# Four PSUM banks for a kernel's first setup products, fewer context copies ahead of the key products, more idle turns, and new orders

**Trace summary.** How to read it: one execution, slowest core, us unless ns; L and a number is a source line. 1 busy time by engine, 2 the same in 40 slices (tenths; PEclk the granted TensorE clock), 3 DMA queues, 4 the chain that set the end, 5 groups by cost and what they waited for, 6 DMA issues and landing times.

```text
span 1270.7 us, 25842 instructions
## 1 busy us (share of the span) xinstructions
PE 1242.9 (98%) x10007; PEld 1016.4 (80%) x10007; DVE 936.7 (74%) x1951; ACT 729.3 (57%) x1610; POOL 562.2 (44%) x685
## 2 busy tenths in 40 slices
PE   8999999999999999999999999999999999999998
PEld 7788887776788888888888888778887888888776
DVE  5889883788677777777777557687777777778763
ACT  4678887424555656655555534465555555556564
POOL 3554532015544543544544312544445454454552
PEclk8999999999999999999999999999999999999999
DMA  4632313010001000000000101000000001000000
GB/s 125 137 96 86 111 51 111 1 15 1 10 2 38 22 6 1 5 26 5 1 1 10 55 3 28 11 1 10 1 18 10 1 10 30 1 1 10 1 2 26
DMA packets 48475, 34.28 MB, mean 27 GB/s; under 512 B 22177, under 2 KB 45536, under 8 KB 48352
## 3 DMA queue, kind: packets, MB, share of 16 engines
q1 hardware_dynamic: 48304, 32.59, 9.3%
q10 hardware_dynamic: 48, 0.01, 0.0%
HBM read 23.26 MB, written 8.39 MB: 25 GB/s over the span
## 4 chain that ended last, share of the span: by engine, by line
PE 85%; DVE 7%; ACT 4%; POOL 2%; issue 1%; DMA 1%; ACTq 0%; SPq 0%; DVEq 0%
PE ps L919 10%; PE ps L853 10%; PE ps L879 9%; PE ps L981 8%; PE ps L992 8%; PE ps L863 7%; PE ps L941 6%; PE ps L821 6%; PE ps L926 5%; PE ps L804 3%; PE ps L1088 2%; PE ps L914 2%; PE ps L889 2%; DVE mx L1409 1%; PE ps L954 1%
## 5 line engine op out<-in xcount | busy, mean ns | idle before, releaser
L1617 POOL TENSOR_TENSOR rstd<-mv,halfneg 128x1 f32<-128x1 f32 x192 | 106.7, 558 | 377.4 <-DVE mv L1378 376.8
L853 PE MATMUL ps<-wk,tt 128*128 128x308 f32 x512 | 145.2, 424 | 1.1 <-issue 0.6
L981 PEld LDWEIGHTS ps<-tt,fc 128*128 128x128 f32 x1024 | 117.5, 192 | 9.8 <-ACT tt L1178 8.6
L1459 DVE TENSOR_TENSOR xt<-xt,ps 128x256 f32<-128x256 f32 x160 | 65.5, 412 | 80.7 <-PE ps L941 43.5
L981 PE MATMUL ps<-tt,fc 128*128 128x128 f32 x1024 | 122.9, 278 | 0.2 <-ACT tt L1178 0.2
L1178 ACT ACTIVATE tt<-ps,cols 128x128 f32<-128x128 f32 x192 | 76.9, 455 | 76.4 <-PE ps L804 76.1
L1420 DVE TENSOR_REDUCE mx<-pr 128x8 f32<-128x616 f32 x128 | 99.7, 780 | 27.2 <-ACT pr L1202 14.5
L853 PEld LDWEIGHTS ps<-wk,tt 128*128 128x128 f32 x512 | 92.6, 190 | 31.5 <-issue 3.7
L1209 ACT ACTIVATE pr<-ps 128x640 f32<-128x640 f32 x128 | 89.8, 708 | 48.6 <-PE ps L879 37.4
L1202 ACT ACTIVATE pr<-pr 128x616 f32<-128x616 f32 x128 | 91.3, 715 | 43.5 <-POOL pr L1656 23.6
L1656 POOL TENSOR_TENSOR front<-mx,front 128x616 f32<-128x616 f32 x64 | 80.0, 1249 | 80.2 <-DVE mx L1409 80.0
(11 more groups left out here) (220 smaller groups left out, 2892.7 us busy)
## 6 DMA issues: line engine op xcount, KB each, us to landing
out_dram<-xt SPq DMA_DIRECT2D x64, 128.0 KB, 1.8
xt<-in_x_dram SPq DMA_DIRECT2D x32, 128.0 KB, 2.1
xt<-out_dram SPq DMA_DIRECT2D x32, 128.0 KB, 2.2
fc<-in_L_xattn_fc_w_dram SPq DMA_DIRECT2D x2, 1024.0 KB, 5.8
wk<-in_L_xattn_wkv_dram SPq DMA_DIRECT2D x4, 512.0 KB, 4.3
front<-in_L_xattn_wkv_dram SPq DMA_DIRECT2D x4, 512.0 KB, 4.5
wo<-in_L_xattn_wo_dram SPq DMA_DIRECT2D x1, 1024.0 KB, 5.7
kb<-in_L_xattn_wq_dram SPq DMA_DIRECT2D x1, 1024.0 KB, 6.0
```

The lines of the kernel that those rows point to most:

```text
L853: last = mm(bank(lane, k)[:, SFROM[k]:SFROM[k] + HB * KEYS], t[:, lane, kc, :], wk[:, kc, b, h0:h0 + HB * KEYS], start=kc == 0, stop=kc == ...
L981: last = mm(bank(lane, c // 4)[:, c % 4 * P:(c % 4 + 1) * P], fc1[:, kc, c * P:(c + 1) * P], t[:, lane, kc, :], start=kc == 0, stop=kc == ...
L1617: p.tensor_tensor(rstd[:, n:n + 1], mv[:, n, 1:2], halfneg[:, :], ALU.pow).then_inc(done["rstd"], 1)
```

**Old kernel.**

| | before |
|---|---|
| median of 3 runs | 1270.13 us (1270.04 to 1271.54) |
| the profiled execution | 1272.37 us, span 1270.7 us |
| TensorE busy | 1242.9 us, 98% |
| VectorE busy | 936.7 us, 74% |
| ScalarE busy | 729.3 us, 57% |
| GpSimd busy | 562.2 us, 44% |
| mean granted TensorE clock | 0.995 |
| chain that ended last | PE 85%, DVE 7%, ACT 4%, POOL 2% |

**Computes.**

```python
# layer 0: attention with 8 heads of 32 on layernorm(x) and layernorm(ctx), then a state scan
x = x + mha(ln(x, g1, beta1), ln(ctx, g1, beta1), W_qkv, b_qkv, W_o, b_o)
U = (ln(x, g2, beta2) @ W_in.T + b_in) @ Bmat
s[t] = silu(s[t-1] @ A.T) + U[t]                 # 1024 steps, state of 64
x = x + s @ Cmat + (program_probs.mean(axis=1) @ W_prog.T + b_prog)[:, None, :]
# layer 1: 16 heads of 64, causal, kvp = ln(ctx) @ wkv + bkv
x = softmax(mask((ln(x) @ wq + bq) @ kp.T / 8)) @ vp @ wo + bo + x
# layer 2: 16 heads of 16 on the raw context, integer mask, layernorm after the residual
x = ln(masked_softmax(x, ctx, mask) @ Wo.T + bo + x)
# layer 3: 16 heads of 16 on ln(ctx), a boolean mask per batch, then an MLP of 1024 with gelu
x = x + attn(ln(x), ln(ctx), xa_mask) @ proj_w + proj_b
x = x + gelu(ln(x) @ fc1_w + fc1_b) @ fc2_w + fc2_b
```

**Patch.** Setup's items are sorted anew: the "pack" of bias columns stands fourth, and all six query, key and value weight turns stand before the two context turns ("zT"). The first eleven items go round banks 6, 7, 4, 5, and the others round 7 and 6. The zT items copy the layer 0 context only; the copies for layers 1 and 3 become steps of their own (`late_act`, `late_dve`) behind the key products. Six idle turns stand ahead of the first zT and eight ahead of the first key product. The epsilon of the context's norm moves into the statistics, which takes one GpSimd instruction out. The strings of all six engines are new.

```diff
-ITEMS = [("w0", i) for i in range(4)] + [("pack", 0)] + [("zT", kc) for kc in range(KC)] + [("w0", 4), ("w0", 5)]
+ITEMS = [("w0", i) for i in range(3)] + [("pack", 0)] + [("w0", i) for i in range(3, 6)] + [("zT", kc) for kc in range(KC)]
...
-ITEM_BANKS = (6, 7)
-IDLE_TURNS = 20
+EARLY = ITEMS.index(("k0", KC - 1)) + 1
+EARLY_BANKS, ITEM_BANKS = (6, 7, 4, 5), (7, 6)
+PLACED = [EARLY_BANKS[n % 4] if n < EARLY else ITEM_BANKS[(n - EARLY) % 2] for n in range(len(ITEMS))]
+IDLE_TURNS = dict(w0=20, zT=6, k0=8)
...
+        steps += [("late_act", 0), ("late_dve", 0)] * (n == EARLY - 1)
...
     "sync": (
-        "2133020a1aaaaaaaaaaaaaa01aaaaa0122aaa33aa001122a3300aaaaa12123310012aa23300aa1213a2300a21213303aa200123201133a1a"
+        "02011233aaaaaaaaaaaaaaaaaaaa10021233001123230a0aaa112233a01021233a00112233aaaaa0011a23a32aa02a2231031aaa133a0b2a"
...
-            for k in range(IDLE_TURNS):
-                turn_in(item_place(1)[:, 0:P], ident[:, :], ident[:, :])
...
-                if n >= len(ITEM_BANKS):
-                    set_up(pe, ITEMS[n - len(ITEM_BANKS)])
+                for k in range(0 if i else IDLE_TURNS.get(kind, 0)):
+                    turn_in(bank(0, 0)[:, 0:P], ident[:, :], ident[:, :])
+                if PLACED[n] in PLACED[:n]:
+                    last_here = max(m for m in range(n) if PLACED[m] == PLACED[n])
+                    set_up(pe, ITEMS[last_here])
+                    if ITEMS[last_here] == ("zT", 0):
+                        pe.wait_ge(done["late_act"], 1)
+                    elif ITEMS[last_here] == ("zT", 1):
+                        pe.wait_ge(done["late_dve"], 1)
...
+                    elif 2 * lane in EARLY_BANKS:
+                        set_up(pe, ("w0", 5), ("k0", KC - 1))
+                        pe.wait_ge(done["late_act"], 1)
+                        pe.wait_ge(done["late_dve"], 1)
...
-                    for dst, gain, bias in ((ctx0, "g0", "be0"), (ctxT["1"], "g1", "be1"), (ctxT["3"], "gc", "bec")):
-                        last = ac(dst[:, i, :], bk[:, 0:AK], ACT.Identity, bias=col[bias][:, i:i + 1], scale=col[gain][:, i:i + 1])
+                    last = ac(ctx0[:, i, :], bk[:, 0:AK], ACT.Identity, bias=col["be0"][:, i:i + 1], scale=col["g0"][:, i:i + 1])
...
+            def late_act(key, run):
+                bk = item_place(ITEMS.index(("zT", 0)))
+                act.wait_ge(set_mm, ITEMS.index(("zT", 0)) + 1)
+                ac(ctxT["1"][:, 0, :], bk[:, 0:AK], ACT.Identity, bias=col["be1"][:, 0:1], scale=col["g1"][:, 0:1])
+                ac(ctxT["3"][:, 0, :], bk[:, 0:AK], ACT.Identity, bias=col["bec"][:, 0:1], scale=col["gc"][:, 0:1]).then_inc(done["late_act"], 1)
...
-                dve.wait_ge(ctx_rstd, 2)
+                dve.wait_ge(ctx_rstd, 1)
...
-                p.tensor_scalar(crs[:, :].unsqueeze(2), cmv[:, :, 1:2], EPS, None, ALU.add).then_inc(ctx_rstd, 1)
-                pool.wait_ge(ctx_rstd, 1)
-                p.tensor_tensor(crs[:, :], crs[:, :], halfneg[0:KEYS, :].to_broadcast([KEYS, BATCH]), ALU.pow).then_inc(ctx_rstd, 1)
+                p.tensor_tensor(crs[:, :], cmv[:, :, 1:2].rearrange("p b n -> p (b n)"), halfneg[0:KEYS, :].to_broadcast([KEYS, BATCH]), ALU.pow).then_inc(ctx_rstd, 1)
```

More of the change, by code:

```diff
@@ L192 @@
                "w2_mm", "wqt_mm", "k_mm", "wk_mm", "vt_mm", "vwo_mm", "v_mm", "scan_mm", "gap_turn", "more_pe"),
-    "scalar": ("item_act", "turned", "query_bias", "expo", "pturn_main", "widen", "rec_t", "u_sb", "gelu", "w2_sb", "wqt_sb", "k1_sb", "vt_sb", "silu", "place", "more_act"),
-    "vector": ("ctx_stats", "ctx_norm", "item_dve", "stats", "aggr", "norm", "bound", "rowmax", "shift", "rowsum", "den_eps", "recip", "weigh",
+    "scalar": ("item_act", "late_act", "turned", "query_bias", "expo", "pturn_main", "widen", "rec_t", "u_sb", "gelu", "w2_sb", "wqt_sb", "k1_sb", "vt_sb", "silu", "place", "more_act"),
+    "vector": ("ctx_stats", "ctx_norm", "item_dve", "late_dve", "stats", "aggr", "norm", "bound", "rowmax", "shift", "rowsum", "den_eps", "recip", "weigh",
                "heads", "resid", "resume", "wk_sb", "vwo_sb", "k_sb", "v_sb", "carry", "ends", "gap", "agree"),
@@ L237 @@
     "tensor": (
[L238 to L250, removed]
-    "vector": (
[L252 to L269, removed]
@@ L270 @@
-    "scalar": (
[L271 to L281, removed]
@@ L282 @@
-    "gpsimd": (
[L283 to L288, removed]
+        "iiiiiiiiiii10ii02ii12i0iii2ii1iiii0ii2ii100231123030210312013310231032310321101230102203203303123021023120001302"
@@ new lines @@
+        "1032011023122312103310312300123012013213102103220213210333213230213003201201112322103203130231323013023100210201"
+        "112320132021303321032012300130132011103210322031233121023012312311320102301222302333131023023aaaaaaaaaaaasasasas"
+        "asasaasaasaasaasaasaasaasaasssasaasasasasaasasaasaasasaasaasasaasaasasaaasaaa0aaaa301012310212030201010102101312"
+        "010200120212131201003030203200120121021000001301201131021321101120313s023312301022023132032212210320120301302313"
+        "1320130331033132101201230232002013102100300312312032210201131023123211201130130332130210220231320322221021301300"
@@ new lines @@
+        "3201231313020310330233213121103210320020131021001230302032123012011313012311112102302303232310220201203221203203"
+        "2103013012312330131010323302132312112013203230210101320120223123031013131202132112311bbbbbbbb3bb32bb3bb2bbb3b3bb"
+        "bbbbbbbbbb2b3b2bbb3b3b2bbbbbbb3b2bbbbb02122021021032130203301201010210311201020030333120301031102130302002013010"
+        "0130310232012201203113132021321111031032033213021022023132032232201213010032023131320130103333012320121130213200"
+        "2021301002003021321231201303113120213211011130230332103212202031320321222201301300230123131302031033023321312101"
@@ new lines @@
+        "3201320020312010021302002321310231013131202132112301101230331230120202313203221222013010032103213313020310333320"
+        "123121103120320020213010031231232232313131021212323033123112123232332132323332323333"),
+    "vector": (
+        "iii211200i01iii2ii00332ii1ii201i0i21i213i01002102001233210123130020133131132330132021323302123003001001012123230"
+        "0322312023130211120002003110232033013031210112201133230222112133103001232200132303113012103220022110333122331103"
+        "2221021330230311011032221032220331030023331031011322230112200300101023132201112220102332303330311122100310330001"
+        "12323011111220203130322112233311032022333120231113120022302203333ssssssssssssssssassasasasasassaaasaasaasaaasaas"
+        "assaaasaassasaasaaa00a0aa0a3313111302202211000010020023111111301222222221000031001101033332011000110220030132213"
+        "0011001023021120210000021112212222000100211010311131003020003003123232321101132233331133230222021101101313110002"
+        "2322332031300000223001330313112221221011220201003131303311211031300002023333233213301101212210132002222021022112"
+        "1103303030200002232333112121120333331133230222021110101311301002323203322031000022003013331322212120022200113331"
+        "1023310011113311012000203322331332331210201001210322212021021211321003033000100321323232211021233332322320323100"
+        "0111011001033111302223300032201030022333133111022222222103311001210031113311102212203300102202313321333233111222"
+        "23221211111322323320132323bb3bbbb3bbb3323bb3bbbb333bb2bb3b222bbbb3bb2bbbbbb30bb000133111200222112000003000322111"
+        "1110112232222221000010011313003301200001000131003313030111000312310110000233223333331211122200310001221222012202"
+        "1113310033000200033232223111110333323211332322202011003131113321103023202320010000223003303311112220012222203001"
+        "3133130021111133101210002022323323232330311111210000312222022120111313000003032003213111323221220333331233132220"
+        "2011111001013210002323331220330000220030133313222021012222103011133023310011113302110010202233323322320330111100"
+        "1023112222002212311113003300220030022122121133310333331133232220201110113011122230023330021030300022003033313122"
+        "1122220223101310033310201101113311021000202233333233312111122322221213322323132312313122132333232333222323233303"
+        "333333213"),
@@ new lines @@
+    "scalar": (
+        "iiiiiiii0120iii1i2ii0ii20012211023130301331320021130031122103120322033032310021020301013220112201323123301301300"
+        "2011230111232102230232133031320230013021201122132132033031320130230011022011221123302330313200120030113011221310"
+        "322032331213002112311030122103223202333310123203aaaaaaaasaassaasaasasaasaaaassaaasaasasasasasasaasssssssssssssss"
+        "ssssssssssssssssss0102030021110132011200200011021231113002230002002201120001311031112210031103033322321220023321"
+        "1022101300303012333103021133121112020030202031103200332112221201113322103011033203323212200213320122010100333023"
+        "1331200321332121101100300220110332200321312212011133102110323030233232222010232100203100013133233311003211233212"
```

(37 more changed lines are left out.)

**Forecast.** The prediction took TensorE, busy 98% of the span, to bound the kernel. 1270.1 less 1.5 us for setup and 3.0 us for the mask stretch gave 1265.6 us, 8 in 10 between 1261.5 and 1269.5 us.

**Effect.** Change in run time: -0.3%.

| | before | after |
|---|---|---|
| median of 14 runs | 1270.36 us | 1266.57 us |
| lowest to highest | 1269.11 to 1271.54 us | 1264.93 to 1268.52 us |
| span of the profiled execution | 1270.7 us | 1265.0 us |
| TensorE busy | 1242.9 us | 1239.5 us |
| TensorE's mean granted clock | 0.995 | 0.999 |

The ratio after to before is 0.997, with a 95% interval of 0.9963 to 0.9978: the changed kernel is 3.8 us faster.

What follows compares the result with a forecast made beforehand.

Steps and rivals of the forecast that it cites:

- Most of the 2.67 us should go, and with it the slow clock; 3.0 us.: Mask stretch, to 68 us: mask loads issued ahead of any put shrink TensorE's wait and slow clock; 3.0 of 4.4 us.
- I count 1.5 us for setup.: Setup near the start: new banks, one context copy before the key products and extra idle turns save 1.5 us.
- If they keep the clock up.: Setup, 10 to 16 us: extra idle turns in TensorE's gaps may keep the clock up, saving up to half of 5.40 us.
- Everything later I count none.: After the two early stretches: same work in slightly other orders, worth about a microsecond either way, counted as none.
- The way to the other side, 1271 us: Late bias pack holds everything behind it, low clock stays, new orders open gaps as long as 2.67 us elsewhere: 1271 us.

**Why the prediction was right in its total and wrong in one of its terms.**

The prediction was 1265.6 us, from 1270.1 less 1.5 us for setup and 3.0 us for the place of the mask loads; measured were 1266.57 us, inside its range of 1261.5 to 1269.5 us, and faster, as forecast, by 3.8 us where 4.5 us were counted.

The main cause of the gain is that the masks no longer hold up GpSimd, and behind it TensorE, because SyncE issues the five mask loads earlier, ahead of the first tiles' puts. GpSimd runs its mask work in a fixed place of its order. In the kernel before it waited 3.75 us there for the loads, the norms behind it came late, TensorE stood 2.67 us for one of them, and then ran at a clock of 0.58 from 64 to 68 us. With only the mask loads moved to an earlier place in the kernel before, everything else untouched, the time fell from 1270.26 to 1266.25 us, with no idle time and full clock there. With only these loads put behind two puts in the changed kernel, the time rose from 1266.57 to 1272.85 us; that is more than their place is worth in the change, since SyncE there waits 4.4 us for the tile of the first put, where the kernel before lost 1.4 us in all to the two puts.

The new orders of the other engines have a share in it that no run separates. The change issues the first mask load 2.7 us earlier, 1.4 us of it by the place ahead of the puts and 1.3 us because the twelve copies before it start earlier, and the mask work starts 1.2 us earlier. The wait of TensorE shrank by 2.06 us, and the other 0.85 us is work that its new order gives it in the meantime.

Point by point:

- **"Most of the 2.67 us should go, and with it the slow clock; 3.0 us."** Right in mechanism, and too small: between 40 and 80 us the changed kernel gains 4.0 us on the matmul work of the kernel before, out of the 4.4 us that the prediction named as the whole stake (2.67 us of wait and 1.7 us of slow clock). The 1.4 us taken off for GpSimd's remaining mask work was too much; 0.61 us of wait was left, and the clock didn't fall. The prediction named the put as what held the loads; that was 1.4 us of SyncE's time, behind 10.2 us of copies that the change leaves ahead of the loads. The Trainium skill, "TensorE: Matmul & The Clock Gate", section "HAM oscillation — how this bites in real kernels", describes waits for a DMA that let TensorE's clock fall, so that the work behind each starts at half rate. The traces agree: with the loads behind two puts a wait of 4.35 us, at the end of a chain that starts at the mask loads, was followed by a clock of 0.50 from 64 to 70 us.

- **"I count 1.5 us for setup."** This is the step that failed. Setup gives nothing. At 40 us the changed kernel is 0.6 us behind in matmul work, and with the new orders the old setup took 1266.72 us and the new one 1266.57 us. Its clock is better, 0.79 against 0.50 from 10 to 16 us, but that is paid for beforehand: the bias pack ahead of three weight turns makes TensorE stand 2.60 us until 9.45 us (0.66 us until 9.21 us before), the context turns start at 12.29 and not 9.37 us, and the key products at 13.98 and not 13.25 us. The prediction named the late pack and the idle turns as costs, set no price on either, and still counted a gain.

- **"If they keep the clock up."** The fourteen extra idle turns do shorten the low clock, and the time is the same without them: 1266.69 us against 1266.57 us. The six ahead of the context turns run at the lower clock and hold up context turns that were ready: from the bias pack's turn to the context turns it's 2.84 us with them and 1.56 us without. Without all fourteen the key products start at 12.64 and not 13.98 us, 0.5 us of that because the pack came earlier in that execution, and take 2.39 us at the lower clock where they took 1.29 us.

- **"Everything later I count none."** Held within the microsecond that the prediction gave it. The medians differ by 3.8 us, and the two stretches sum to 3.4 us in the traces. The lead of 3.4 us at 80 us is 3.6 us at 200 us; behind that the profiled executions are further apart than the medians, by 5.7 us at the end, 1.4 us or so of it from one low stretch of the clock at 228 to 232 us in the kernel before.

- **The way to the other side, 1271 us,** by a late pack and new gaps, didn't come about in the changed kernel. It's what the new setup does with the old orders: 1276.12 us, with the clock at its lower level up to 24 us.

The two terms missed in opposite directions, 2.1 us too much for setup and 1.0 us too little for the masks, so the total is nearer than its parts, and that is luck.

**What to carry to other kernels.**

A load issued from an in-order engine can stop engines that don't use it: here SyncE's order stopped GpSimd, and VectorE and TensorE behind it. Look at which step stands ahead of it in the issue order, and at who does long work behind its landing, before touching the engine that the profile calls busy. On the side of the issue, twelve small copies laying out values held SyncE for 10.21 us; a load that something waits for belongs ahead of such a batch. The Trainium skill, "DMA: Bandwidth & Descriptors", section "Rules for kernel authors", says that spreading DMAs over the engines that issue them saves only issue time. Issue time is what the masks lacked here; no run spread them.

When a change bundles a rearrangement with newly searched orders, run each half with the other half's old form: here the orders alone gave everything, and the new setup, by itself, cost 5.9 us.

A better clock isn't a gain before the waits and fillers that bought it are counted; the start of the next needed product shows the balance.

**What the runs showed of the hardware.**

The clock fell in one execution and not in another after the same idle time. TensorE's timeline in the scan of the kernel before, and then in that of the kernel with the masks loaded early:

```profile
222.60 0.49 PE L1103 MATMUL ps<-zt,aT 128*128 128x128 f32 x2 [0.38 <-DVE zt L1524]
...
225.78 0.49 PE L1103 MATMUL ps<-zt,aT 128*128 128x128 f32 x2 [1.26 <-DVE zt L1524]
...
231.73 1.06 PE L1035 MATMUL ps<-pr,wqT 64*128 64x154 f32 x12
```

```profile
217.78 0.49 PE L1103 MATMUL ps<-zt,aT 128*128 128x128 f32 x2 [0.39 <-DVE zt L1524]
...
220.96 0.49 PE L1103 MATMUL ps<-zt,aT 128*128 128x128 f32 x2 [1.26 <-DVE zt L1524]
...
225.46 1.06 PE L1035 MATMUL ps<-pr,wqT 64*128 64x154 f32 x12
223.00:227.00 4.00, 3.95 (x40) 3.03 (x40) 3.66 (x9) 1.50 (x6) 0.00 (x0) 1.00 0.00 0
```

The waits are the same, 1.26 us in both, with the same work around them. The first was followed by a clock of 0.60 from 228 to 232 us, the second by 1.00 (the last line is a window). With the new setup and the old orders the waits there were 0.38 and 1.25 us, and the clock stayed full too. Such a stretch is worth about 1.4 us here: from the turn behind the 1.26 us to the same later products it's 5.95 us in the kernel before (225.78 to 231.73) and 4.50 us in the other (220.96 to 225.46). That is more than a third of the whole gain, which one profile can't tell from an effect of the change. Repeated runs can. The profiled execution of the kernel before had a mean clock of 0.995; of 25 others, 23 had 0.996 or 0.997, and the two with 0.995 were the slowest, at 1272.15 us.

A wait can cost more than itself: from the changed kernel to the one with its loads behind two puts, TensorE's wait grew by 3.7 us (0.61 to 4.35), and the time by 6.3 us. The clock is the rest: behind the wait the same matmuls took 5.85 us at the lower level (64.93 to 70.78 us) and 3.44 us at full clock in the changed kernel (61.23 to 64.67 us), 2.4 us more.
